# Last weights quantised in three fp32 passes, norm passes moved ahead of the modulation, one more filler, and the hidden maximum taken in the multiplying pass

**Profiler page.** One profiled execution on the slowest core, in us unless ns is written; L12 is line 12 of the kernel. 1 busy time (PEld: TensorE's weight loads), 2 busy tenths in 40 slices (PEclk: granted clock), 3 DMA queues, 4 the chain that ended last, 5 costly groups with the idle time before them and its releaser, 6 DMA issues.

```text
span 90.6 us, 2054 instructions; the slowest of 8 cores (90.1 to 90.6 us)
## 1 busy us (share of the span) xinstructions
PE 82.6 (91%) x803; PEld 64.0 (71%) x803; DVE 57.1 (63%) x156; ACT 33.9 (37%) x84; POOL 17.6 (19%) x49
## 2 busy tenths in 40 slices
PE   5988989989988899999999999999998999969960
PEld 1577768678866697697699669967884999525250
DVE  0748049613866642286287779978788965586860
ACT  5120487433430414359506540512007684306200
POOL 6776305984000024000000000000000800000000
PEclk9999999999999999999999999999999998888888
DMA  1999889999999999999999999971000000000002
GB/s 51 139 317 299 266 289 300 310 303 357 342 317 320 354 302 319 326 326 298 331 347 322 326 362 309 362 266 65 0 0 0 11 0 0 0 0 0 4 0 58
DMA packets 4188, 18.79 MB, mean 207 GB/s; under 512 B 593, under 2 KB 978, under 8 KB 3026
## 3 DMA queue, kind: packets, MB, share of 16 engines
q1 hardware_dynamic: 4034, 18.59, 64.7%
q10 hardware_dynamic: 144, 0.07, 0.3%
HBM read 18.52 MB, written 0.13 MB: 206 GB/s over the span
## 4 chain that ended last, share of the span: by engine, by line
PE 71%; DVE 14%; DMA 4%; issue 4%; ACT 3%; DVEq 0%; SPq 0%
PE ps L347 33%; PE ps L571 6%; PE ps L644 5%; DMA w_emb<-in_w_emb 4%; PE ps L624 4%; PE ps L560 3%; PE ps L580 2%; PE ps L422 2%; PE ps L525 2%; PE ps L353 2%; PE ps L550 2%; PE ps L440 2%; PE ps L497 1%; ACT vblk L697 1%; PE ps L503 1%
## 5 line engine op out<-in xcount | busy, mean ns | idle before, releaser
L347 PE MATMUL ps<-xmT,w_qkv_g 128*128 128x128 f32 x112 | 13.3, 277 | 0.0
L347 PEld LDWEIGHTS ps<-xmT,w_qkv_g 128*128 128x128 f32 x112 | 12.9, 192 | 0.1
L353 PE MATMUL ps<-warm 128*128 128x512 bf16 x36 | 11.2, 461 | 1.1 <-POOL eps L264 1.1
L353 PEld LDWEIGHTS ps<-warm 128*128 128x128 bf16 x36 | 4.0, 115 | 5.7 <-issue 4.0
L764 ACT ACTIVATE kh<-ps,pack 128x128 f32<-128x128 f32 x16 | 4.6, 368 | 8.8 <-PE ps L347 6.8
L347 PE MATMUL ps<-w_qkv_g,xmT 128*128 128x512 f32 x16 | 7.6, 599 | 0.0
L336 POOL TENSOR_TENSOR xc<-mod,late 128x256 f32<-128x256 f32 x1 | 0.7, 727 | 32.9 <-DVE mod L1081 32.9
L571 PE MATMUL ps<-w_out,aT 128*128 128x256 f32 x24 | 5.9, 388 | 0.0
L963 DVE TENSOR_TENSOR qh<-ps,pack 128x512 f32<-128x512 f32 x4 | 2.8, 692 | 3.8 <-PE ps L347 3.8
L571 PEld LDWEIGHTS ps<-w_out,aT 128*128 128x128 f32 x24 | 4.4, 190 | 1.0 <-issue 0.5
L992 DVE STREAM_TRANSPOSE hpT<-hpr 32x128 f32<-32x128 f32 x16 | 4.8, 303 | 0.3
(11 more groups left out here) (203 smaller groups left out, 164.1 us busy)
## 6 DMA issues: line engine op xcount, KB each, us to landing
w_qkv_g<-in_w_qkv SPq DMA_DIRECT2D x4, 1536.0 KB, 26.5
w_out<-in_w_out SPq DMA_DIRECT2D x2, 1024.0 KB, 33.3
w_ff<-in_w_ff SPq DMA_DIRECT2D x2, 1024.0 KB, 38.8
wgu<-in_w_gate_up SPq DMA_DIRECT2D x1, 1408.0 KB, 24.7
ada_w<-in_ada_w SPq DMA_DIRECT2D x2, 512.0 KB, 10.4
rows<-in_rows SPq DMA_DIRECT2D x1, 768.0 KB, 12.9
wdn<-in_w_down SPq DMA_DIRECT2D x1, 768.0 KB, 33.8
late<-in_late SPq DMA_DIRECT2D x1, 640.0 KB, 40.5
```

Source lines behind the costliest of these rows:

```text
L347: last = mm(dst, w, m, start=(k == 0), stop=(k == len(pairs) - 1))
L353: mm(ps[:, b, :], warm[:, :], warm[:, :].unsqueeze(1).broadcast_to([P, 4, P]), start=True, stop=True)
```

**Timings so far.**

| | before |
|---|---|
| time, median of 3 runs (lowest to highest) | 92.93 us (91.79 to 92.98) |
| profiled execution, span of the slowest core | 90.6 us (8 cores: 90.1 to 90.6) |
| TensorE busy | 82.6 us, 91% |
| VectorE busy | 57.1 us, 63% |
| ScalarE busy | 33.9 us, 37% |
| chain that ended last | TensorE 71%, VectorE 14%, DMA 4% |
| granted TensorE clock, 40 to 66 us and 75 to 90.6 us | 1.00 and 0.81 |

**Task.**

```python
# L0_cond: xn = rms_norm(x) * g_norm * (1 + scale) + shift, with scale, shift = split(emb @ W_emb + b_emb)
def activation_quant(x):
    scale = 127.0 / jnp.clip(jnp.max(jnp.abs(x), axis=-1, keepdims=True), 1e-05, None)
    return jnp.clip(jnp.round(x * scale), -128, 127) / scale

def weight_quant(w):
    scale = 1.0 / jnp.clip(jnp.mean(jnp.abs(w)), 1e-05, None)
    return jnp.clip(jnp.round(w * scale), -1, 1) / scale

def bitlinear(x, w):
    return jnp.einsum('bsh,oh->bso', activation_quant(x), weight_quant(w))

# x: (tokens, 256), w_gate_up: (1408, 256), w_down: (256, 704)
gate, up = jnp.split(bitlinear(rmsnorm(x, norm_weight), w_gate_up), 2, axis=-1)
hidden = jnp.square(jax.nn.relu(gate)) * up
x = x_before + bitlinear(hidden, w_down)
```

**Patch.** The third quantised weight (`w_down`) takes scale and lower limit in one pass, upper limit and rounding constant in the second, and the subtraction in the third, all reading fp32. At the start the pass that multiplies with `g_norm` and the inverse root comes first for both halves. The fillers at the start are eight, not seven. The gate and up products are split at 384 of 704 columns instead of 352. The magnitude of `up` and, for the second part, its sign are taken by ScalarE; VectorE multiplies the squared gate with the magnitude and takes the running maximum in the same instruction; the scaling of the first part multiplies gate, inverse maximum and `up`, and the second part gets its sign back in its last pass.

```diff
-            keep_warm(7, 7)
+            keep_warm(8, 7)
...
             for c in range(4):
-                accumulate(gu_ps[c], [(xqT[:, k, :], wguq[:, k, c * FH:(c + 1) * FH]) for k in range(KD)]
-                           ).then_inc(sem("gu_made"), 1)
+                first = c // 2 * F
+                cols = slice(first + SPLIT[c % 2].start, first + SPLIT[c % 2].stop)
+                accumulate(gu_ps[c], [(xqT[:, k, :], wguq[:, k, cols]) for k in range(KD)]).then_inc(sem("gu_made"), 1)
...
-            f(rg[:, 0:FH], gu_ps[0], ACT.Relu).then_inc(sem("relu_made"), 1)
-            act.wait_ge(sem("relu_made"), 1)
-            f(rg[:, 0:FH], rg[:, 0:FH], ACT.Square).then_inc(sem("relu_squared"), 1)
+            f(rg[:, SPLIT[0]], gu_ps[0], ACT.Relu).then_inc(sem("hidden_parts"), 1)
+            for j in range(2):
+                act.wait_ge(sem("gu_made"), 3 + j)
+                f(up_size[:, SPLIT[j]], gu_ps[2 + j], ACT.Abs).then_inc(sem("hidden_parts"), 1)
             act.wait_ge(sem("second_relu"), 1)
-            f(rg[:, FH:F], rg[:, FH:F], ACT.Square).then_inc(sem("relu_squared"), 1)
+            f(rg[:, SPLIT[1]], rg[:, SPLIT[1]], ACT.Square).then_inc(sem("hidden_parts"), 1)
+            f(up_sign, gu_ps[3], ACT.Sign).then_inc(sem("hidden_parts"), 1)
...
-            f(hid[:, HB * P:F], hid[:, HB * P:F], ACT.Identity, bias=round_to[:, :], scale=q8[:, 3:4]).then_inc(sem("h_scaled1"), 1)
+            f(q8[:, 12:13], q8[:, 3:4], ACT.Copy, scale=127.0).then_inc(sem("hidden_parts"), 1)
+            act.wait_ge(sem("hidden_parts"), INV127)
+            f(hid[:, SPLIT[1]], hid[:, SPLIT[1]], ACT.Identity, bias=round_to[:, :], scale=q8[:, 12:13]).then_inc(sem("h_scaled1"), 1)
...
+            dve.wait_ge(sem("rstd0_made"), 1)
             for k in range(KD):
+                mark(f"xn_rms{k}", V.scalar_tensor_tensor(xn[:, k, :], xT[:, k, :], g_norm[:, k:k + 1], rstd0[:, :], ALU.mult, ALU.mult
+                                                          ).then_inc(sem("vector_steps"), 1))
+            for k in range(KD):
+                dve.wait_ge(sem("vector_steps"), at[f"xn_rms{k}"])
                 dve.wait_ge(sem("mod1_made"), 2 * k + 1)
-                mark("xn_scaled", V.scalar_tensor_tensor(xn[:, k, :], mod_ps[k][0], b_scale[:, k:k + 1], xT[:, k, :], ALU.add, ALU.mult
+                mark("xn_scaled", V.scalar_tensor_tensor(xn[:, k, :], mod_ps[k][0], b_scale[:, k:k + 1], xn[:, k, :], ALU.add, ALU.mult
                                                          ).then_inc(sem("vector_steps"), 1))
                 dve.wait_ge(sem("vector_steps"), at["xn_scaled"])
-                dve.wait_ge(sem("rstd0_made"), 1)
-                mark("xn_rms", V.scalar_tensor_tensor(xn[:, k, :], xn[:, k, :], g_norm[:, k:k + 1], rstd0[:, :], ALU.mult, ALU.mult
-                                                      ).then_inc(sem("vector_steps"), 1))
-                dve.wait_ge(sem("vector_steps"), at["xn_rms"])
...
-            for step in range(3):
-                quantise(2, step)
+            w, wq, j = PIECES[2]
+            mark("wdn_floored", V.tensor_scalar(w, w, wstat[:, 2 + j:3 + j], -1.0, ALU.mult, ALU.max).then_inc(sem("vector_steps"), 1))
+            dve.wait_ge(sem("vector_steps"), at["wdn_floored"])
+            mark("wdn_rounded", V.tensor_scalar(w, w, 1.0, ROUND, ALU.min, ALU.add).then_inc(sem("vector_steps"), 1))
+            dve.wait_ge(sem("vector_steps"), at["wdn_rounded"])
+            V.tensor_scalar(wq, w, ROUND, None, ALU.subtract).then_inc(sem("wq_made"), 1)
...
-            for j, half in enumerate((first, second)):
-                dve.wait_ge(sem("gu_made"), 3 + j)
-                dve.wait_ge(sem("relu_squared"), 1 + j)
-                mark(f"hid_made{j}", V.tensor_tensor(hid[:, half], gu_ps[2 + j], rg[:, half], ALU.mult).then_inc(sem("vector_steps"), 1))
...
-            mark("hmax_made", V.tensor_reduce(hmax2[:, 0:1], hid[:, 0:F + 1], AX.X, ALU.max, apply_absolute_value=True).then_inc(sem("vector_steps"), 1))
-            dve.wait_ge(sem("vector_steps"), at["hmax_made"])
-            mark("hpart_made", V.tensor_scalar(col[S_MAX], hmax2[:, 0:1], 1.0 / 127.0, None, ALU.mult).then_inc(sem("vector_steps"), 1))
+            mark("first_squared", V.tensor_tensor(rg[:, SPLIT[0]], rg[:, SPLIT[0]], rg[:, SPLIT[0]], ALU.mult).then_inc(sem("vector_steps"), 1))
...
+            dve.wait_ge(sem("hidden_parts"), SIZE0)
+            mark("hmax_first", V.tensor_tensor_reduce(hid[:, SPLIT[0]], rg[:, SPLIT[0]], up_size[:, SPLIT[0]], 1.0 / 127.0, col[S_FLOOR],
+                                                      ALU.mult, ALU.max, col[S_FIRST]).then_inc(sem("vector_steps"), 1))
+            dve.wait_ge(sem("vector_steps"), at["hmax_first"])
+            dve.wait_ge(sem("hidden_parts"), SQUARE1)
+            mark("hmax_made", V.tensor_tensor_reduce(hid[:, SPLIT[1]], rg[:, SPLIT[1]], up_size[:, SPLIT[1]], 1.0 / 127.0, col[S_FIRST],
+                                                     ALU.mult, ALU.max, col[S_MAX]).then_inc(sem("vector_steps"), 1))
...
+            mark("h_scaled0", V.scalar_tensor_tensor(hid[:, SPLIT[0]], rg[:, SPLIT[0]], col[S_INV], gu_ps[2], ALU.mult, ALU.mult
+                                                     ).then_inc(sem("vector_steps"), 1))
+            dve.wait_ge(sem("vector_steps"), at["h_scaled0"])
+            V.tensor_scalar(hq[:, SPLIT[0]], hid[:, SPLIT[0]], ROUND, ROUND, ALU.add, ALU.subtract).then_inc(sem("hq_made"), 1)
+            dve.wait_ge(sem("h_scaled1"), 1)
+            dve.wait_ge(sem("hidden_parts"), SIGN1)
+            V.scalar_tensor_tensor(hq[:, SPLIT[1]], hid[:, SPLIT[1]], ROUND, up_sign, ALU.subtract, ALU.mult).then_inc(sem("hq_made"), 1)
```

More of the change, by code:

```diff
@@ L34 @@
 F = 704
-FH = F // 2
 KB = (F + P - 1) // P
+HB = KB // 2
+SPLIT = (slice(0, HB * P), slice(HB * P, F))
+RELU0, SIZE0, SIZE1, SQUARE1, SIGN1, INV127 = range(1, 7)
 ROUND = 12582912.0
@@ L150, in build @@
         z, squares, res, y_gated = (emb_room[:, j * D:(j + 1) * D] for j in range(4))
-        q8 = sb("q8", [P, 12])
+        q8 = sb("q8", [P, 14])
         hmax2 = sb("hmax2", [P, 2])
@@ L160, in build @@
         qkv2_room = w_qkv2[:, :, :, :].rearrange("p c k n -> p (c k n)")
-        rg, hid = qkv2_room[:, 0:F], qkv2_room[:, F:2 * F + 1]
+        rg, hid = qkv2_room[:, 0:F], qkv2_room[:, F:2 * F]
+        up_size, up_sign = qkv1_room[:, 0:F], qkv1_room[:, F:F + F - HB * P]
         quant_used = KD * 2 * F + KB * D
@@ L201, in build @@
         xqT_ps = bank(5, cols=KD * N // 2).bitcast(BF16)
-        gu_ps = [bank(c, cols=FH) for c in range(4)]
-        HB = KB // 2
+        gu_ps = [bank(c, cols=SPLIT[c % 2].stop - SPLIT[c % 2].start) for c in range(4)]
         hqT_ps = [bank(b, cols=HB * N // 2).bitcast(BF16).rearrange("p (k n) -> p k n", k=HB) for b in (6, 4)]
@@ L1082, in _ @@
             unit(1)
-            for step in range(3):
-                quantise(2, step)
+            w, wq, j = PIECES[2]
[4 more added lines that the diff above has]
+            V.tensor_scalar(wq, w, ROUND, None, ALU.subtract).then_inc(sem("wq_made"), 1)
             dve.wait_ge(sem("mod_kept_gate2"), 1)
-            S_STD, S_ZMAX, S_MAX, S_INV, S_RSTD, S_STEP, S_CUBE, S_LEAST, S_HALF, S_EPS = range(10)
-            col = [q8[:, j:j + 1] for j in range(10)]
+            S_STD, S_ZMAX, S_MAX, S_INV, S_RSTD, S_STEP, S_CUBE, S_LEAST, S_HALF, S_EPS, S_FLOOR, S_FIRST = range(12)
+            col = [q8[:, j:j + 1] for j in range(12)]
             dve.wait_ge(sem("xc_biased"), 1)
@@ L1120, in _ @@
             dve.wait_ge(sem("vector_steps"), at["cube_inv"])
-            mark("least_made", V.tensor_scalar(hid[:, F:F + 1], col[S_LEAST], 1e-5, None, ALU.mult).then_inc(sem("vector_steps"), 1))
-            first, second = slice(0, FH), slice(FH, F)
+            mark("least_made", V.tensor_scalar(col[S_FLOOR], col[S_LEAST], 1e-5 / 127.0, None, ALU.mult).then_inc(sem("vector_steps"), 1))
             dve.wait_ge(sem("gu_made"), 2)
-            V.tensor_scalar(rg[:, second], gu_ps[1], 0.0, None, ALU.max).then_inc(sem("second_relu"), 1)
@@ L1126, in _ @@
-            for j, half in enumerate((first, second)):
-                dve.wait_ge(sem("gu_made"), 3 + j)
-                dve.wait_ge(sem("relu_squared"), 1 + j)
-                mark(f"hid_made{j}", V.tensor_tensor(hid[:, half], gu_ps[2 + j], rg[:, half], ALU.mult).then_inc(sem("vector_steps"), 1))
-            dve.wait_ge(sem("vector_steps"), at["hid_made0"])
-            dve.wait_ge(sem("vector_steps"), at["hid_made1"])
-            dve.wait_ge(sem("vector_steps"), at["least_made"])
-            mark("hmax_made", V.tensor_reduce(hmax2[:, 0:1], hid[:, 0:F + 1], AX.X, ALU.max, apply_absolute_value=True).then_inc(sem("vector_steps"), 1))
+            V.tensor_scalar(rg[:, SPLIT[1]], gu_ps[1], 0.0, None, ALU.max).then_inc(sem("second_relu"), 1)
@@ new lines, in _ @@
+            dve.wait_ge(sem("hidden_parts"), RELU0)
```

(14 more changed lines are left out.)

**Effect.** Faster: a run takes 0.68% less time than it did.

| | before | after |
|---|---|---|
| time, median of 22 runs each | 92.56 us | 91.67 us |
| ratio after / before | | 0.9932, 95% interval 0.9905 to 0.9960 |
| profiled execution, slowest core | 90.6 us | 91.1 us |
| the other seven cores of it | 90.1 to 90.6 us | 88.4 to 89.4 us |

The change makes the kernel faster by 0.68%, with an interval of 0.40% to 0.95%; of 92.56 us that is 0.63 us, between 0.37 and 0.88. The ratio leaves disturbed executions out and the medians do not, which is why they lie further apart (0.89 us).

The account below looks back on a forecast made before the run. Where the change acts, a serial chain of small operations between engines bounds the kernel; between those places TensorE is almost always busy. Start 0.35 plus end 0.3 gives 0.65 us off 92.93, so 92.2 us, range 91.1 to 92.9.

Parts of the forecast that it names:

- Start, the norm pass taken off the path: Start, second half: TensorE's wait until 9.14 us loses one norm pass with hand-over, 0.38 us, of which 0.35 is kept.
- Start, the filler: Start: the eighth filler costs about 0.4 us ahead of the sum of squares, mostly covered by the weights' load.
- Last weights: Last weights' third pass: fp32 input adds about 0.8 us, but VectorE idled 1.74 us behind it, so no effect.
- End, the reciprocal 0.5 us earlier: End: the reciprocal starts near 84.5 us instead of 84.99, 0.5 us earlier, with ScalarE's chain setting the pace.
- ScalarE's chain: End: two magnitudes and one square, about 0.5 us each, from 82.5 to 84.0 us, set the pace to the reciprocal.
- End, why only 0.3 us of it arrives: End: fillers holding TensorE and one more ScalarE pass let some 0.3 of 0.5 us reach the result.
- The twelve fillers: End, ahead of the transposes: the fillers hold TensorE until about 85.8 us, limiting the gain.
- ScalarE's extra one-column pass: End: ScalarE has a one-column pass more ahead of its scaling, near 0.3 us.
- The strongest rival: End: product with running maximum costs both apart, about 0.9 us each; kernel takes 93.2 us; no separate chance given.
- the second product: End: the second product with its maximum, after ScalarE's chain and before the reciprocal, takes about 0.4 us.

**Why the prediction was right in its sum, and which steps of it missed.**

The prediction was that the kernel gets 0.65 us shorter, by 0.35 at the start and by 0.3 at the end. Measured were 0.63 us (0.37 to 0.88). That the two figures lie within 0.02 us is luck: the interval is more than ten times as wide, and one term was too large by 0.07 to 0.09 us, the other too small by 0.04. The forecast time, 92.2 us, counted from the 92.93 us of three runs (92.93 less 0.65 is 92.28, so it was also rounded down); the median of 22 runs before was 92.56 us, and after came to 91.67.

The main cause is the shorter end: from the gate and up products to the store the cores take 6.69 us instead of 7.03, 0.34 us less, and the new end put in alone gives just that on every core with the same granted clock (its time was 0.9932 of before, 0.9896 to 0.9968). Second come the norm passes moved ahead of the modulation, 0.26 to 0.28 us: put in alone they shorten the median way from the second modulation group to the key sums from 2.90 to 2.62 us, and the shortest on any core from 2.77 to 2.51. Together 0.60 to 0.62 us, close to the measured 0.63. By stage:

- **Start, the norm pass taken off the path: right in its direction, mis-sized.** It was priced at a pass with its hand-over, 0.38 us, and kept at 0.35. It gave 0.26 to 0.28. The step left out the other input of VectorE's last pass, which adds a result of the modulation matmuls. Before, that pass began 0.37 us or more after the last of these matmuls ended; with the norm passes ahead it begins 0.11 us after, on six of eight cores. So 0.26 us is what there was to win. TensorE still waits a little for the second half of `xn`: on the core read its eight projection matmuls take 1.38 us, and on another core of that execution 1.16, where `xn` came in time.
- **Start, the filler: the step was incomplete.** It was said to cost about 0.4 us that the weights' load mostly covers. It seems to do a second thing: with seven fillers the first eight modulation matmuls took 1.3 us or more on 21 of 40 profiled cores, with eight on 6 of 24, the others 1.06 to 1.23 us. These are eight executions, so chance is not ruled out. Yet the filler alone left the key sums where they were (9.86 us against 9.84), and the changed kernel with seven fillers came to 0.9943 (0.9907 to 0.9979) of before. The filler alone took the kernel to 0.9977 (0.9938 to 1.0016), that is from 0.57 us faster to 0.15 us slower; what it brings within that stays open.
- **Last weights: right that it costs nothing.** VectorE still idled 1.38 us behind the passes, and with the new passes alone the kernel took 1.002 of before (0.9982 to 1.0058). Their size was off: the third pass took 0.96 us, 0.4 more than the 0.56 of before, where 0.8 more was forecast.
- **End, the reciprocal 0.5 us earlier: right in size, wrong in cause.** It came 0.54 us earlier, but ScalarE's chain did not set it. That chain of two magnitudes and a square took 1.17 us (81.74 to 82.91) and not the 1.5 reckoned, as its passes overlap. VectorE set the pace: from its ReLU at 81.34 to the reciprocal at 83.69 it waited for no other engine. The new order put the square of the first part on it (0.55 us), and the products with maximum take 0.62 and 0.55 us with their read-outs, where about 0.4 had been reckoned for the second. The two errors cancelled.
- **End, why only 0.3 us of it arrives: the amount was right, the reason failed.** The twelve fillers were said to hold TensorE. With ten the stretch stayed 6.70 us, and TensorE waited 0.40 us for VectorE. Of the 0.54 us won at the reciprocal 0.35 reach the transposes. The other 0.19 go where a two-operand scaling of 0.42 us became a product that also reads `up` from PSUM, 0.61 us. ScalarE's extra one-column pass (0.20 us) ends no wait on this chain: the second part's scaling is done at 84.84, and VectorE turns to that part at 84.87, behind the rounding of the first part, with which the transposes begin.

The strongest rival, that a product with a running maximum costs what both cost apart (0.9 us each), did not come true: 0.62 and 0.55 us.

By the Trainium skill, page "VectorE: DVE Perf Modes", section on the TRN2 errata, an fp32 sum of two tensors of N elements takes (N + 151) / 0.96 ns. Put to a product of 384 elements that is an estimate of 0.56 us; the squaring pass took 0.55, so the trace agrees. For 320 elements it is an estimate of 0.49 us, above the 0.4 reckoned for the second product, which took 0.55.

**What to carry to other kernels.**

A pass moved off the path gives back only the time until the next operation's other inputs are there, so read when those end before pricing the pass: 0.26 us here, for a pass of 0.38. Work moved from one engine to two still has to be added up on each: here VectorE took over a square and its three-operand product grew by 0.19 us, nearly all of the 0.20 us that was lost between the reciprocal and the store. When a change has several parts, stretches between fixed events, compared between cores of one granted clock, separate effects of 0.3 us that the times of a dozen runs can't.

**What the runs showed of the hardware that was not expected.**

TensorE's granted clock fell to 0.81 at about 73 us on some cores and not on others, in one execution. On core 1 of the changed kernel the windows read (stretch, its length; busy time of the five engines; granted clock, DMA share, GB/s):

```profile
66.00:73.00 7.00, 6.77 (x50) 5.44 (x49) 6.45 (x16) 4.44 (x11) 2.05 (x2) 1.00 0.01 4
73.00:75.00 2.00, 2.00 (x17) 2.00 (x17) 0.56 (x2) 1.45 (x2) 0.00 (x0) 0.83 0.00 0
75.00:89.00 14.00, 10.91 (x64) 5.95 (x62) 9.80 (x34) 3.95 (x12) 0.00 (x0) 0.81 0.03 10
```

and on core 6 of the same execution:

```profile
75.00:89.00 14.00, 8.86 (x59) 4.74 (x58) 9.35 (x33) 3.95 (x12) 0.00 (x0) 1.00 0.03 10
```

With the filler alone cores 0 and 1 had a mean of 0.995 and 1.000, and cores 2 and 3 of the same die 0.967 and 0.963. In all eight profiles the fallen grant came in pairs of neighbours (0 and 1, 2 and 3, 4 and 5, 6 and 7), never on one core of a pair alone. Full grant is worth 0.5 us in the middle (70.58 against 71.08) and 0.18 to 0.2 us in the end, as much as one part of this change. By the Trainium skill, page "TensorE: Matmul & The Clock Gate", section "Seeing it yourself", a current limiter takes a whole die to 13/16; the size agrees with the 0.81 of the rows, the reach does not, and here the measurement decides.

At the start the granted clock reads 1.00, yet the fillers of 512 columns start 0.43 us apart, which is 1.2 GHz, the lower level; their weight loads show the spacing in the changed kernel's timeline, core 3:

```profile
1.89 0.15 PEld L355 LDWEIGHTS ps<-warm 128*128 128x128 bf16 x1 [0.28 <-issue]
...
2.31 0.15 PEld L355 LDWEIGHTS ps<-warm 128*128 128x128 bf16 x1 [0.28 <-issue]
```

The first matmuls behind them came at either rate: one group of eight took 1.80 us and the next, alike, 1.05. By the same page of the Trainium skill, section "What's actually happening", the lower level is the default, which activity lifts, at a point that varies from run to run. The trace agrees: of all first groups 27 of 64 ran slow, and the rest did not.

On core 3 of the changed kernel two of VectorE's fp32 passes over 1536 elements began while GpSimd was working (69.56 to 71.68 us) and took 1.39 and 1.37 us; the third, begun once GpSimd was done, took 0.96. The third pass has one arithmetic step less, but that is not the cause: at 47.55 and 50.82 us of the same core two fp32 passes with two steps over 1408 elements took 0.95 and 0.88 us, with GpSimd idle. GpSimd's own two passes, of one size, took 0.73 and 1.32 us, the long one beginning while VectorE's 1.39 us pass ran. So the rows look as if each engine waited for the other's pass; no run moved GpSimd's passes away to show it. The page "VectorE: DVE Perf Modes" of the Trainium skill, section on the perf-mode tiers, has 1.23 us for 2048 fp32 elements at two a cycle, by which 1536 would be 0.92 us, an estimate; the 0.96 agrees.
